# Tiles taken in pairs in the softmax loop, and a depthwise filter laid out on 128 partitions

## The chip, the cores and the metric

One Trainium2 chip, one core. The metric is the device time of one launch in microseconds (us): the time before is 2568.77 us, the median of three runs (2567.49 to 2574.01). TensorE is called PE, VectorE DVE, ScalarE ACT, GpSimd POOL and SyncE SP, as in the profile.

## The reference, cut to what matters

Four images (B = 4) of 96 channels and 64x64 pixels, float32, go through four residual layers. The change touches layer 0 and the hand-over from layer 2 to layer 3. Layer 0 is a softmax attention on group-normalised pixels, with 3 heads of 32 channels, and a 5x5 depthwise filter of v beside it:

```python
kv = einsum('oc,bchw->bohw', kv_w, x)              # k, v: 3 heads x 32 channels x 4096 pixels
q_samp = einsum('oc,bchw->bohw', q_w, x_samp)      # x_samp: mean over 2x2 pixels, 1024 points
lepe = conv_general_dilated(v, lepe_w, (1, 1), [(2, 2), (2, 2)], feature_group_count=C) + lepe_b
attn = softmax(einsum('bhdn,bhdm->bhnm', k, q_samp) * scale, axis=-2)      # over the 4096 pixels
distribution = einsum('bhdn,bhnm->bhdm', v, attn)
...                                                # 3x3 neighbourhoods weighted with a softmax over 9
out = einsum('oc,bchw->bohw', proj_w, out + lepe) + proj_b
```

Layer 1 is a 3x3 convolution, layers 2 and 3 have an attention and a feed-forward part; in layer 3 the attention part is a Fourier transform over the 4096 pixels between two linear maps (`h = x @ w1`, ..., `y @ w2`).

## The kernel before, in words

An outer loop takes one image after the other. For each image eight phases run one after the other, each a block in which the engines have instruction streams of their own, written out by hand and tied by semaphores; between two phases all engines meet. `group_norm_phase`, `attention_phase` and `distribute_phase` are layer 0, then follow group norm, `conv_phase`, `norm_ffn_phase` (layer 2), `spectral_phase` and `norm_ffn_phase` (layer 3).

`attention_phase` has two parts.

The front part projects the normalised image into k (8 chunks of 512 pixels), q (2 chunks) and v (8 chunks, channels first, and again 8 groups `t`, pixels first). ACT copies each product out as f16 (`high`), DVE makes the f16 remainder of k and q (`rest`), and SP stacks the parts for each head by DMA into `m.ks` and `m.qs`. As soon as the stacks of head 0 have landed, the search for the maximum of each softmax column starts. It needs 192 max products of 128x512 (L452), 64 for each head; eight of them, one per pixel chunk, make up one group M with 128 query points. Of the eight results DVE reduces three straight from PSUM (chunks 0, 3 and 6, L575), ACT copies five to f16 (L523), and DVE folds those five (L582, L584, L585). Such products are issued between the v and t projections, 68 in all before the loop.

The loop part has 96 tiles T (3 heads x 32 tiles of 128 pixels). For each tile PE makes the scores in two products (L499, `slot(T)`, two slots of two PSUM banks), ACT takes the exponential (L544), and PE weighs: for two tiles together eight products of 32 columns in four column groups (L466), four of them beside each tile. Beside each of the first 62 tiles stand two more max products, in banks 6 and 7, so that each must wait until the product two before it has been read. At the last tile of a head the row of maxima of the next head is turned by PE (L478, `turn_row`) and copied by ACT (L527). DVE puts the depthwise filter into the gaps: 25 taps x 4 slabs of 16 rows = 100 pieces of 96x1024 (L267, L268), each adding one tap to one slab; 84 in the loop, three for every four tiles while max products are about, and 16 in `distribute_phase`.

`distribute_phase` is a pipeline over eight groups of rows: logits (L682), masked and shifted by DVE, exponentials on ACT, scaled by POOL (L819), turned (L705), and summed up in PSUM on top of the projection of the filter's output (L714).

Where layer 2 ends, `lay` (L1207) lets ACT write the normalised image to `m.xn` in pixel order, 512 pixels at a time, and in `spectral_phase` `lift` (L1437) takes every 32nd pixel of it as stationary operand:

```python
xt = m.xn[0:CA, :].rearrange("p (i q) -> p q i", q=PB)
ins = pe.matmul(hidden_bank(g)[:, r * H2:(r + 1) * H2], xt[:, 2 * g + r, :], m.w1a[:, :],
                start=True, stop=True)
```

## Time and profile before

| | |
|---|---|
| median of three runs | 2568.77 us (2567.49 to 2574.01) |
| the profiled execution, its own time | 2567.86 us |
| its span in the profile | 2566.6 us |
| busy: PE / DVE / ACT / POOL | 2125.8 / 1758.8 / 1340.8 / 163.2 us |
| mean granted clock of PE | 0.878 of full speed |
| set-up until the first image's normalisation | 0 to 63.4 us |
| image 1: front of attention / loop / distribute and group norm | 63.4 to 133.7 / to 334.3 / to about 395 us |

The table is read from the top: the span is 1.3 us shorter than the execution's own time, so a change of the span is a change of the time. The four images run the same code; each takes some 625 us of the span, and the first is used for the close view. Busy shares are means over phases that have different limits.

### The profile page before, as it was taken

The page shows a single profiled execution, that of the slowest core. Times are in us where ns is not written, and L with a number is a line of the kernel's source. Part 1 is how long each engine was busy: PE and PEld are TensorE (multiplying, and loading weights), DVE is VectorE, ACT ScalarE, POOL GpSimd, SP SyncE. Part 2 cuts the span into 40 slices and gives each one's busy share as a digit, 9 for nine tenths or more (in the row PEclk, how much of TensorE's full clock was granted, in tenths as well). Part 3 has the DMA queues.
Part 4 walks back from the last instruction along what each step waited for, and adds up shares of the span by engine and source line. Part 5 has one row for each costly group of instructions (what it writes and reads, how often), then busy time and mean ns, then how long its engine had stood idle before and what let it go on. Part 6 is the DMA issues. An engine that isn't in the chain of part 4 may idle for free. (4 is left out here: it accounts for less than half of the span.)

```text
span 2566.6 us, 33305 instructions
## 1 busy us (share of the span) xinstructions
PE 2125.8 (83%) x12104; PEld 1191.4 (46%) x12104; DVE 1758.8 (69%) x2880; ACT 1340.8 (52%) x2632; POOL 163.2 (6%) x201
## 2 busy tenths in 40 slices
PE   0988978899689896889868889798986889779896
PEld 0422155589332214559824222566872321356795
DVE  3778975645668888475476888837647789865556
ACT  0577642535467763254446775425554677434464
POOL 1000010200100001030010000111001000011101
PEclk9789978888779998889876999798987799889887
DMA  5300000000130000000021000000013000000001
GB/s 160 71 1 1 1 1 1 1 1 1 51 71 1 1 1 1 1 1 1 26 58 39 1 1 1 1 1 1 1 32 91 1 1 1 1 1 1 1 1 50
DMA packets 14662, 43.24 MB, mean 17 GB/s; under 512 B 4950, under 2 KB 6583, under 8 KB 13848
## 3 DMA queue, kind: packets, MB, share of 16 engines
q1 hardware_dynamic: 14492, 41.01, 6.1%
q8 instruction: 102, 1.67, 0.3%
q14 instruction: 68, 0.56, 0.1%
HBM read 22.91 MB, written 6.29 MB: 11 GB/s over the span
## 5 line engine op out<-in xcount | busy, mean ns | idle before, releaser
L268 DVE SCALAR_TENSOR_TENSOR arena<-arena,lepew 96x1024 f32<-96x1024 f32 x384 | 475.0, 1273 | 0.0
L544 ACT ACTIVATE arena<-ps 128x1024 f32<-128x1024 f32 x384 | 392.5, 1022 | 73.5 <-PE ps L499 69.9
L466 PE MATMUL ps<-arena 128*32 128x512 f32 x1536 | 410.8, 615 | 1.9 <-DVE arena L605 1.5
L466 PE MATMUL ps<-arena,ones 128*32 128x512 f32 x1536 | 410.7, 615 | 0.0
L523 ACT ACTIVATE arena<-ps 128x512 f16<-128x512 f32 x480 | 277.8, 597 | 161.7 <-PE ps L452 161.3
L452 PE MATMUL ps<-arena,query_stack 96*128 96x512 f16 x768 | 271.1, 439 | 70.6 <-DVE partial_max L575 62.5
L575 DVE TENSOR_REDUCE partial_max<-ps 128x1 f32<-128x512 f32 x288 | 196.5, 687 | 164.8 <-PE ps L452 159.4
L499 PE MATMUL ps<-query_stack,arena 97*128 97x512 f16 x768 | 238.1, 392 | 5.6 <-ACT query_stack L527 5.6
L452 PEld LDWEIGHTS ps<-arena,query_stack 96*128 96x128 f16 x768 | 66.2, 107 | 364.5 <-DVE partial_max L575 193.7
L499 PEld LDWEIGHTS ps<-query_stack,arena 97*128 97x128 f16 x768 | 65.8, 100 | 173.9 <-issue 122.0
L1107 PE MATMUL ps<-centering,x_image 96*128 96x96 f32 x768 | 122.0, 312 | 25.7 <-DVE arena L1269 16.9
L1107 PEld LDWEIGHTS ps<-centering,x_image 96*128 96x128 f32 x768 | 116.9, 226 | 56.7 <-DVE arena L1269 39.2
L884 PE MATMUL ps<-arena,conv_high 128*96 128x512 f16 x288 | 117.8, 409 | 26.7 <-DVE arena L963 26.7
L466 PEld LDWEIGHTS ps<-arena 128*32 128x32 f32 x1536 | 56.3, 109 | 170.4 <-issue 110.3
L1337 POOL TENSOR_TENSOR x_image<-x_image,arena 96x512 f32<-96x512 f32 x64 | 75.8, 1187 | 737.9 <-DVE arena L1298 737.9
L1472 PE MATMUL ps<-arena,dft_second 128*128 128x192 f32 (+1 forms) x528 | 122.6, 354 | 0.0
L886 PE MATMUL ps<-arena,conv_low 128*96 128x512 f16 x288 | 116.7, 405 | 0.0
L937 ACT ACTIVATE arena<-ps 128x96 f32<-128x96 f32 x128 | 30.3, 251 | 161.7 <-PE ps L897 161.7
L799 ACT ACTIVATE arena<-arena,row_values 128x102 f32<-128x102 f32 x128 | 47.0, 369 | 122.9 <-DVE row_values L747 122.9
L819 POOL TENSOR_TENSOR arena<-arena,row_values 128x408 f32<-128x408 f32 x32 | 27.7, 867 | 1263.4 <-DVE row_values L754 1263.4
L1223 ACT ACTIVATE arena<-ps 128x1536 f16<-128x1536 f32 x64 | 92.9, 1452 | 21.5 <-PE ps L1142 19.1
L1472 PEld LDWEIGHTS ps<-arena,dft_second 128*128 128x128 f32 (+1 forms) x528 | 96.5, 204 | 12.3 <-issue 8.0
(198 smaller groups left out, 3857.1 us busy)
## 6 DMA issues: line engine op xcount, KB each, us to landing
arena<-arena SPq DMA_DIRECT2D x72, 128.0 KB, 2.3
arena<-in_x SPq DMA_DIRECT2D x20, 384.0 KB, 6.1
x_image<-in_x SPq DMA_DIRECT2D x4, 1536.0 KB, 9.3
out<-x_image SPq DMA_DIRECT2D x16, 384.0 KB, 3.0
dft_second<-in_tf SPq DMA_DIRECT2D x1, 3168.0 KB, 17.6
query_stack<-arena SPq DMA_DIRECT2D x36, 64.0 KB, 2.0
idft_first<-in_ui SPq DMA_DIRECT2D x1, 2112.0 KB, 16.2
arena<-in_ffw SPq DMA_DIRECT2D x4, 144.0 KB
```

What stands on the lines that cost most here:

```text
L268: return dve.scalar_tensor_tensor(out=dst, in0=src, scalar=m.lepew[:, tap:tap + 1], in1=dst, op0=ALU.mult, op1=ALU.add)
L452: pe.matmul(mbank(k), m.qs[0:C, h, mt * 128:(mt + 1) * 128], m.ks[0:C, h, ch * CH:(ch + 1) * CH], start=True, stop=True).then_inc(s["max_m ...
L466: ins = pe.matmul(acc(c, g), w, m.e[:, (2 * r + g % 2) % 4, c * CH:(c + 1) * CH], start=rr == 0, stop=rr == NT // 2 - 1)
L499: ins = pe.matmul(slot(T)[:, c * CH:(c + 1) * CH], m.ks[0:C + 1, h, t * 128:(t + 1) * 128], m.qs[0:C + 1, h, c * CH:(c + 1) * CH], start=T ...
L523: act.activation(m.mx[:, M % 2, i, :], mbank(k), ACT.Copy).then_inc(s["copied"], 1)
L544: act.activation(m.e[:, T % 4, :], slot(T), ACT.Exp).then_inc(s["exped"], 1)
L575: dve.tensor_reduce(m.pmax[:, M, 1 + i:2 + i], mbank(k), AX.X, ALU.max).then_inc(s["reduced"], 1)
L884: pe.matmul(conv_bank(j), m.conv_a[:, tap, :], stack_a[:, r0:r1, 1 + dx:1 + dx + HW], start=tap == 0, stop=False)
L886: pe.matmul(conv_bank(j), m.conv_b[:, tap, :], stack_b[:, r0:r1, 1 + dx:1 + dx + HW], start=False, stop=False)
L1107: ins = pe.matmul(centre_bank(n)[:, r * C:(r + 1) * C], chunk(g)[:, r * 128:(r + 1) * 128], m.center, start=True, stop=True)
L1223: act.activation(up16[g % 2], up_banks, ACT.Copy).then_inc(s["up"], 1)
L1472: ins = pe.matmul(out[:, i * H2:(i + 1) * H2], m.tf[rows, k, i0:i0 + 2 * R], g[t % 3][rows, i * H2:(i + 1) * H2], start=False, stop=i == l ...
```

## The change

It has four parts.

1. **Pairs.** The loop is over 48 pairs of tiles. For a pair PE issues the four score products together, then two max products, then all eight weighing products of the pair before, then two more max products; ACT puts its copies behind the first and the second exponential. There are 72 max products ahead of the loop (`EARLY`, nine whole groups M, all in four banks) and 120 beside the first 30 pairs. In the first eight groups M, DVE reduces two results (chunks 0 and 4) and folds six, afterwards three and five as before. The fold is cut in two (`fold_halves`, `finish`), with the filter pieces and the reductions placed between. The first row of maxima goes to bank 2.
2. **Front.** The order of projections is k, four v, q, four v, t, with eight banks for k. klo moves from `m.lepe` to `m.tiles`, where the exponentials will be, so PE waits for all k stacks before the loop.
3. **Filter on 128 partitions.** `m.vp` holds four slabs of 20 rows with their halos (POOL copies them, two instructions), and three DMAs bring the last slab in three groups of 32 channels to partitions 96 to 127 beside the first three slabs. The filter has 25 x 3 = 75 pieces of 128x1024, 69 in the loop and 6 in `distribute_phase`. The pieces of the third slab come last, each waiting for the one before. The projection of the filter's output takes three products instead of one for the last two of eight groups.
4. **Hand-over.** `lay` writes `m.xn` so that the 128 pixels that one `lift` takes lie together.

In the loop, PE's row before the change, one tile with its max products (L452 max product, L499 score, L466 weighing):

```order
L452 MATMUL ps<-arena,query_stack 128x512 x2
L499 MATMUL ps<-query_stack,arena 128x512 x2
L466 MATMUL ps<-arena 32x512 x2
L466 MATMUL ps<-arena,ones 32x512 x2
L452 MATMUL ps<-arena,query_stack 128x512 x2
```

The same place after the change, one pair (L492 max product, L502 score, L518 weighing):

```order
L502 MATMUL ps<-query_stack,arena 128x512 x4
L492 MATMUL ps<-arena,query_stack 128x512 x2
L518 MATMUL ps<-arena 32x512 x2
L518 MATMUL ps<-arena,ones 32x512 x2
L518 MATMUL ps<-arena 32x512 x2
L518 MATMUL ps<-arena,ones 32x512 x2
L492 MATMUL ps<-arena,query_stack 128x512 x2
```

The scores of two tiles now stand together, and so do the weighing products, with the max products in twos between the two sorts.

DVE at the same place before, one group M (L575 reduction from PSUM, L582 to L585 the fold, L268 a filter piece):

```order
L575 TENSOR_REDUCE partial_max<-ps 128x1
L268 SCALAR_TENSOR_TENSOR arena<-arena,lepew 96x1024
L575 TENSOR_REDUCE partial_max<-ps 128x1
L268 SCALAR_TENSOR_TENSOR arena<-arena,lepew 96x1024
L575 TENSOR_REDUCE partial_max<-ps 128x1
L582 TENSOR_TENSOR arena<-arena 128x1024
L584 TENSOR_TENSOR arena<-arena 128x512 x2
L585 TENSOR_REDUCE partial_max<-arena 128x1
L268 SCALAR_TENSOR_TENSOR arena<-arena,lepew 96x1024
```

And after (L635 reduction, L645 first half of the fold, L653 and L654 its rest, L275 filter):

```order
L275 SCALAR_TENSOR_TENSOR arena<-arena,lepew 128x1024 x2
L645 TENSOR_TENSOR arena<-arena 128x1024
L635 TENSOR_REDUCE partial_max<-ps 128x1 x2
L653 TENSOR_TENSOR arena<-arena 128x512 x2
L654 TENSOR_REDUCE partial_max<-arena 128x1
L635 TENSOR_REDUCE partial_max<-ps 128x1
```

Three filter pieces beside a group M have become two (three in three of the groups), and the piece no longer stands between every two reductions.

The diff, cut to its core:

```diff
-FILTER_PIECES = 25 * HW // SLAB
-FILTER_LATER = 16
+SLABS = HW // SLAB
+HALO = SLAB + 4
+WIDE = SLABS - 1
+FILTER_PIECES = 25 * WIDE
+FILTER_LATER = 6
...
 def filter_place(p):
-    half, q = p // (FILTER_PIECES // 2), p % (FILTER_PIECES // 2)
-    return q // 2, 2 * half + q % 2
+    return (p // 2, p % 2) if p < 50 else (p - 50, 2)
+
+def filter_before(p):
+    return p - 2 if p < 50 else p - 1
...
+    src = vp_slabs(m)[:, slab, dy:dy + SLAB, dx:dx + HW]
+    dst = m.lepe.rearrange("p (s a b) -> p s a b", s=WIDE, b=HW)[:, slab]
...
+    khi, klo = (v.bitcast(F16) for v in (m.lepe[0:C, 0:N // 2], m.tiles[0:C, NQ:NQ + N // 2]))
+    LEAD = NCH
+    EARLY = NM + LEAD
+    PER_PAIR = 4
+    def reducers(M):
+        return (0, 4) if M < MT else (0, 3, 6)
...
+        b = 4 + k % 4 if k < EARLY else 6 + k % 2
+        return m.ps[:, b * CH:(b + 1) * CH]
...
+    groups = ks + vs[:4] + [("q", j) for j in range(NQ // CH)] + vs[4:] + [("t", j) for j in range(NT // 4)]
+    banks = [g if g < 12 else g - 8 if g < 14 else (g - 14) % 4 for g in range(len(groups))]
+    banks[8:12] = range(4)
+    def early(g):
+        i = g - (len(groups) - EARLY // NCH)
+        return range(NCH * i, NCH * (i + 1)) if i >= 0 else ()
+    def beside(r):
+        k = EARLY + PER_PAIR * r
+        return list(range(k, k + PER_PAIR)) if k < HEADS * NM else []
+    EXTRA = (7, 17, 27)
... SP
+            sp.wait_ge(s["halos"], 2)
+            for j in range(WIDE):
+                sp.dma_start(vp[C:128, j], vp[THIRD * j:THIRD * j + THIRD, WIDE]).then_inc(s["wide"], 16)
... PE
+            for r in range(PAIRS):
+                h, rr = r // PER_HEAD, r % PER_HEAD
+                last = rr == PER_HEAD - 1 and h + 1 < HEADS
+                score(2 * r)
+                score(2 * r + 1)
+                if last:
+                    turn_row(h + 1, min(EARLY + PER_PAIR * r, HEADS * NM) - 1)
+                if not last:
+                    for k in beside(r)[:2]:
+                        max_product(k)
+                if r > 0:
+                    weigh(r - 1)
+                if last and beside(r):
+                    pe.wait_ge(s["row"], h + 2)
+                for k in beside(r)[0 if last else 2:]:
+                    max_product(k)
+            weigh(PAIRS - 1)
... DVE
+            for r in range(PAIRS):
+                h, rr = r // PER_HEAD, r % PER_HEAD
+                mine = [k for k in beside(r) if by_dve(k)]
+                M = (EARLY + PER_PAIR * r) // NCH
+                if rr == 0 and h > 0:
+                    close_sums(h - 1)
+                if not mine:
+                    if r == (HEADS * NM - EARLY) // PER_PAIR:
+                        finish(HEADS * MT - 1)
+                    filters(2)
+                elif r % 2 == 0:
+                    reduce_chunk(mine[0])
+                    finish(M - 1)
+                    reduce_chunk(mine[1])
+                    filters(1)
+                else:
+                    filters(2 if r in EXTRA else 1)
+                    fold_halves(M)
+                    reduce_chunk(mine[0])
... POOL
+            pool.tensor_copy(vp[0:C, 1:SLABS, 0:2, :], vp[0:C, 0:WIDE, SLAB:SLAB + 2, :]).then_inc(s["halos"], 1)
+            pool.tensor_copy(vp[0:C, 0:WIDE, SLAB + 2:HALO, :], vp[0:C, 1:SLABS, 2:4, :]).then_inc(s["halos"], 1)
... distribute_phase
+                    if g < WIDE * SLAB // RPC:
+                        pe.matmul(bank(6 + g % 2, C), m.proj, m.lepe[0:C, g * CH:(g + 1) * CH], start=True, stop=False)
+                    else:
+                        for j in range(WIDE):
+                            w = SLAB * HW * j + CH * (g - WIDE * SLAB // RPC)
+                            pe.matmul(bank(6 + g % 2, C), m.projx[C:128, j, :], m.lepe[C:128, w:w + CH],
+                                      start=j == 0, stop=False)
...
-                for _ in range(3 if i < G - 2 else 0):
+                for _ in range(1 if i < G - 1 else 0):
... norm_ffn_phase, spectral_phase
-                act.activation(m.xn[0:C, g * CH:(g + 1) * CH], turn_bank(n), ACT.Copy).then_inc(s["laid"], 1)
+                by_column = m.xn[0:C, :].rearrange("p (q i) -> p i q", q=LOW)
+                act.activation(by_column[:, rows * g:rows * (g + 1), :],
+                               turn_bank(n).rearrange("p (i q) -> p i q", q=LOW), ACT.Copy).then_inc(s["laid"], 1)
...
-    xt = m.xn[0:CA, :].rearrange("p (i q) -> p q i", q=PB)
+    xt = m.xn[0:CA, :].rearrange("p (q i) -> p q i", q=PB)
```

## Rows read from the trace of the kernel before

**Rows 1.** The page, part 2: PE's granted clock in 40 slices, in tenths.

```profile
PEclk9789978888779998889876999798987799889887
```

**Rows 2.** Busy time by stretch, image 1: us, PE, PEld, DVE, ACT, POOL, PEclk, DMA.

```profile
82.90:133.60 50.70, 44.74 (x148) 23.83 (x148) 35.16 (x60) 30.09 (x56) 0.00 (x0) 0.61 0.30 70
...
334.30:372.00 37.70, 24.98 (x132) 19.33 (x133) 33.09 (x39) 11.31 (x48) 2.60 (x3) 0.64 0.00 0
```

**Rows 3.** Timeline, PE alone, one part of the loop: start, us, instruction [idle before].

```profile
160.62 0.60 PE L499 MATMUL ps<-query_stack,arena 97*128 97x512 f16 x2
161.14 0.62 PE L466 MATMUL ps<-arena 128*32 128x512 f32 x2
...
162.14 0.39 PE L452 MATMUL ps<-arena,query_stack 96*128 96x512 f16 x1
163.41 0.39 PE L452 MATMUL ps<-arena,query_stack 96*128 96x512 f16 x1 [0.88 <-DVE partial_max L575]
163.64 0.60 PE L499 MATMUL ps<-query_stack,arena 97*128 97x512 f16 x2
```

**Rows 4.** Timeline, DVE alone, the same place.

```profile
161.48 1.27 DVE L268 SCALAR_TENSOR_TENSOR arena<-arena,lepew 96x1024 f32<-96x1024 f32 x1
162.68 0.68 DVE L575 TENSOR_REDUCE partial_max<-ps 128x1 f32<-128x512 f32 x1
```

**Rows 5.** Busy time in the stretch of one whole group M.

```profile
163.41:172.33 8.92, 8.04 (x48) 1.87 (x49) 7.69 (x11) 6.75 (x9) 0.00 (x0) 1.00 0.01 2
```

**Rows 6.** Timeline, PE, a tile of the loop without max products.

```profile
327.49 0.60 PE L499 MATMUL ps<-query_stack,arena 97*128 97x512 f16 x2
...
329.03 0.60 PE L499 MATMUL ps<-query_stack,arena 97*128 97x512 f16 x2
```

**Rows 7.** Timeline, PE, the turned row between heads 0 and 1.

```profile
206.44 1.53 PE L478 MATMUL ps<-identity,neg_max 128*1 128x128 f32 x8 [2.59 <-DVE neg_max L590]
```

**Rows 8.** Timeline, PE, the front's last projections, and the loop's first score.

```profile
119.63 1.86 PE L360 MATMUL ps<-wv,x_normed 96*128 96x96 f32 x8
121.28 1.91 PE L452 MATMUL ps<-arena,query_stack 96*128 96x512 f16 x4
122.99 1.86 PE L360 MATMUL ps<-wv,x_normed 96*128 96x96 f32 x8
...
133.66 0.59 PE L499 MATMUL ps<-query_stack,arena 97*128 97x512 f16 x1 [1.19 <-ACT query_stack L527]
```

**Rows 9.** Timeline, PE, in the distribute phase.

```profile
351.93 1.10 PE L705 MATMUL ps<-identity,arena 128*102 128x128 f32 x4 [5.54 <-POOL arena L819]
...
360.86 1.09 PE L705 MATMUL ps<-identity,arena 128*102 128x128 f32 x4 [4.79 <-POOL arena L819]
...
371.59 1.03 PE L682 MATMUL ps<-pooled,x_normed 96*128 96x102 f32 x8
...
381.31 1.02 PE L714 MATMUL ps<-arena,proj 96*96 96x512 f32 x2
```

**Rows 10.** Timeline, DVE, three filter pieces in the distribute phase.

```profile
361.05 3.67 DVE L268 SCALAR_TENSOR_TENSOR arena<-arena,lepew 96x1024 f32<-96x1024 f32 x3
```

**Rows 11.** Timeline, PE, the lift and the product after it.

```profile
542.92 1.98 PE L1437 MATMUL ps<-w1a,x_normed 97*128 97x192 f32 x8
544.73 1.91 PE L1449 MATMUL ps<-dft_first,arena 128*96 128x128 f32 x16
```

**Rows 12.** Timeline, PE, the second transform, products of 192 columns too.

```profile
597.85 0.81 PE L1472 MATMUL ps<-arena,dft_second 128*128 128x192 f32 x4
598.50 0.33 PE L1469 MATMUL ps<-bias_parts,bias_rows 96*128 96x384 bf16 x1
```

**Rows 13.** Groups by line and form, ACT: count | busy us, mean ns | idle before.

```profile
L1546 ACT ACTIVATE arena<-ps 96x512 f32<-96x512 f32 x60 | 62.3, 1052 | 1.5 <-PE ps L1484 1.5
...
L1207 ACT ACTIVATE x_normed<-ps 96x512 f32<-96x512 f32 x32 | 18.3, 583 | 2.3 <-PE ps L1118 2.3
```

**Rows 14.** The page, part 6: DMA issues, count, KB each, us to landing.

```profile
arena<-arena SPq DMA_DIRECT2D x72, 128.0 KB, 2.3
```

More of the change, by code:

```diff
@@ L341, in project @@
         kind, j = groups[g]
-        if g >= 4:
-            pe.wait_ge(s["rest"] if g - 4 < len(kq) else s["high"], g - 3)
+        before = [i for i in range(g) if banks[i] == banks[g]]
+        if before:
+            released(pe, before[-1])
         xc = m.xn[0:C, j * CH:(j + 1) * CH]
@@ new lines, in _ @@
+            pe.wait_ge(s["high"], len(groups))
+            turn_row(0, EARLY - 1)
+            pe.wait_ge(s["ones"], 16)
+            for h in range(HEADS):
+                pe.wait_ge(s[f"qstack{h}"], 16 * 3)
+                for half in range(2):
+                    pe.wait_ge(s[f"kstack{h}{half}"], 16 * 3)
+            for r in range(PAIRS):
[11 more added lines that the diff above has]
+                if last and beside(r):
@@ L637, in _ @@
+            filters(HERE)
             close_sums(HEADS - 1)
             dve.wait_ge(s["filtered"], HERE)
+        @block.gpsimd
+        def _(pool):
+            pool.wait_ge(s["high"], max(g for g, (kind, _) in enumerate(groups) if kind == "v") + 1)
+            pool.tensor_copy(vp[0:C, 1:SLABS, 0:2, :], vp[0:C, 0:WIDE, SLAB:SLAB + 2, :]).then_inc(s["halos"], 1)
+            pool.tensor_copy(vp[0:C, 0:WIDE, SLAB + 2:HALO, :], vp[0:C, 1:SLABS, 2:4, :]).then_inc(s["halos"], 1)
     ph.clear()
@@ L987, in _ @@
             norm(0)
[L988 to L989 removed]
+            for i in range(STRIPS):
+                if i + 1 < STRIPS and i > 0:
                     norm(i + 1)
```

275 lines of the change are left out of this document (133 added, 142 removed).

## The prediction

> **What bounds the kernel now.** I began with the page's clock line [rows 1]: PE's granted clock is between 0.7 and full in every slice, so stretches at half speed (1.2 GHz) recur in each image and must be told from stretches at 2.4 GHz before any product is costed. Then busy time by stretch for image 1. In the front, PE is busy 44.74 of 50.7 us at a mean clock of 0.61 while DVE is busy only 35.16; in the distribute phase DVE leads with 33.09 of 37.7 us [rows 2]. So the front is set by PE at half clock, the distribute phase by DVE.
>
> The loop (133.7 to 334.3 us in the table, 200.6 us, the largest part of an image) needed the timeline. With max products PE runs at full clock and never rests, except at one place in each group M: the first max product goes at 162.14, the second only at 163.41, idle 0.88 us "<-DVE partial_max" [rows 3]. Undisturbed, products follow every 0.21 us (half of the 0.43 us that four products in 1.71 us at half clock show in [rows 8]), so 1.05 us are lost. What made DVE late is in its own row: a filter piece of 1.27 us begun at 161.48, and the reduction behind it only at 162.68 [rows 4]. The next such place is 172.33, so one group M takes 8.92 us, in which PE is busy 8.04, DVE 7.69 and ACT 6.75 us [rows 5]. Without the loss it would be 7.87 us, or 1.97 a tile. Where max products have run out, a tile takes 1.54 us (327.49 to 329.03) [rows 6], and PE is the bound.
>
> **The change part by part**, for one image, then times four.
>
> *The loop.* Two things fall away. First, switching: from the first score of a tile to its first weighing product go 0.52 us (160.62 to 161.14) [rows 3] for two products worth 0.43, so one change between the two sorts costs 0.09 to 0.10 us. A pair has two such changes where two tiles had four: 0.2 us a pair. The bounds are nothing (the gap belongs to each product) and 0.3. I take 0.2. Second, the wait: each product that DVE must read now has a whole weighing block between it and the one that needs its bank, or is followed by no filter piece. DVE's work for a group drops by one piece: 7.69 - 1.22 = 6.5 us (three pieces in a row take 3.67 [rows 10]), ACT's stays at 6.75. PE needs 7.87 - 2 x 0.2 = 7.47. So PE leads; walking the rows through one group, the last reduction of an odd pair ends about 0.2 us after PE wants its bank. I take 7.7 us a group (bounds 7.47 and 8.92).
> - 15 groups x 7.7 = 115.5 us. Three of them hold a third piece: 1 us each, 3.
> - 18 pairs without max products: 2 x 1.54 - 0.2 = 2.88 us, together 51.8. DVE has two pieces of 1.27 plus a short hop there, since the third slab's pieces hang on each other, some 2.7 us: covered, but closely.
> - The turned rows: now PE waits 2.59 us for the maxima and turns for 1.53 [rows 7], and falls to half clock. The new order closes the maxima a pair earlier. I take 1 us each for two rows.
> - `close_sums` of head 0 stands first in DVE's pair, ahead of reductions and filter, and waits for weighing; PE's max products queue behind: 2.5 us.
> - Start at half clock 3.5 us, and the last pair's weighing 1.8 us.
>
> Sum 180.1 us against 200.6: -20. (The same count of before, 15.5 x 8.92 + 34 x 1.54 plus rows and start, comes out 4 us too high, so the count is not too kind.) The new wait for all k stacks in front of the loop, and the three slab DMAs behind them on SP, cost nothing: a copy within SBUF lands in 2.3 us [rows 14], and some 40 us of max products cover the queue. Uncovered, the three would cost 3 to 7 us once an image. POOL's halo copies fall where DVE waits for the stacks.
>
> *The front.* A t projection takes 1.65 us (119.63 to 121.28), a max product 0.43 [rows 8], at half clock. Now the eight v projections are done before q's stack lands, and nine groups M follow: 8 x 0.43 = 3.4, then eight of 1.65 + 3.4 = 5.06: 44 us from 82.9, to 127; as some of it runs at full clock, I take 126. The last maxima no longer pass through two banks: turning, row and first score come 4.4 us later, at 130.4, against 133.66 [rows 8]. -3.3 us. Bounds 0 and -9 (full clock, DVE as the bound at some 4.2 us a group).
>
> *Distribute.* DVE drops ten pieces, 12.2 us. PE gets it only in part. PE waits 5.54 and 4.79 us on POOL, which waits for DVE, before the first two turns [rows 9]. By hand the first turn comes 4.5 us earlier, the second 6.5 us. From the second turn on PE has no gap to the stage's end, first at half clock, then at full (the logits at 371.59 take 1.03 us [rows 9]); I move this whole run, its rise included, 6.1 us forward. The filter's projection costs 0.86 us a product (1.02 less the last one's tail [rows 9]) and two groups take three: +3.5 us on an unbroken PE. Together -2.6 (bounds -6 and +3).
>
> *Hand-over.* Eight lift instructions take 1.81 us (542.92 to 544.73), 0.226 each [rows 11]; four of the same 192 columns in the second transform, with packed operands, 0.65, 0.163 each [rows 12]. With 64 in an image: -4.0, bounded by 0; I take -3.8. The Trainium skill, "TensorE: Matmul & The Clock Gate", section "Step-by-step: what each phase is for", says that loading weights goes by column count; by that alone the spacing of the pixels would be free and this gain nil. The trace gives 0.226 and 0.163 for equal columns, which speaks against it. In return ACT writes with a stride. A write of 512 with a stride takes 1.052 us in `leave`, the packed `lay` 0.583 [rows 13]: +0.47 each; eight in an image, most beside other work, three or so in the chain at the phase's end: +1.5 (bounds 0 and 3.8). The Trainium skill, "SBUF — State Buffer", section "Door 1: The DMA port swizzle", says SBUF is read and written in lines of 16 bytes and leaving a line costs; the write rows agree.
>
> Sum per image: -20 - 3.3 - 2.6 - 3.8 + 1.5 = -28.2; four: -112.8; one more large load in set-up +0.6. From the profiled execution's 2567.86 us: 2455.7. It lies 0.9 us under the median, so 2456.
>
> **The rivals.**
> - *Another wait takes the old one's place* (0.12). DVE or ACT, in order, still meets PE once a group, and M stays at 8.92 us. For: only 0.7 us of slack on ACT and 1 on DVE, and ACT now has copies between two exponentials of a pair. Against: in the trace both are well under 8.92. Of the loop's 20 us, 8 are left (rows turned and start): -16.2 an image, 2504 us.
> - *The front runs at full clock* (0.13). For: denser max products, and [rows 2] shows a mean above half. Against: in [rows 8] PE works without a gap and is still at half clock. DVE bounds at 4.2 a group: 6 us less an image, 2432.
> - *The lift gains nothing* (0.08), load by columns: 15 us more, 2471.
> - *The added work eats it* (0.03): DVE's freed time isn't on the path and PE's extra products and ACT's strided writes cancel the rest: about 2567.
> - *Slower: the loop falls to half clock* (0.04). Place: the groups M. If PE's short waits now come at each block's edge and the clock drops, a group costs 7.5 us more; from 28.2 / 7.5 = 3.8 of 15 groups on the kernel is slower. At seven: 24.3 us an image, 2665. Against: the granted clock of [rows 5] is 1.00, with PE's loss in the group.
>
> **The numbers.** 0.60 for the forecast, 2456, by itself 2430 to 2485. The whole range, 2425 to 2500, leaves out the unchanged waits (0.12), the cancelled gain and the slower case: 0.19. Faster by over 0.3% (about what a measurement can tell from no change, 8 us): 0.93; same 0.03; slower 0.04.
>
> **What would show it.** Right: the distance of two group M starts in the loop near 7.7 us, the wait of L492 on DVE small; loop near 180 us; pairs without max products 2.88 us; first score about 67 us after normalisation starts in image 1; lift 0.163 apart; `lay` 1.05 us. Wrong: M at 8.9; idle PE before L502 for ACT; clock under 1 in the loop; pieces of 128 partitions taking longer than 1.27 us (each extra tenth costs DVE 7 us an image); the tail of the distribute phase longer than 3.5 us through the three-fold products.

## The result, and the profile after

The changed kernel takes 2401.91 us (median of four runs, 2401.03 to 2410.01) against 2571.39 us (2567.49 to 2574.23) for the kernel before on the same chip: a ratio of 0.9349, 95% interval 0.9323 to 0.9374. The forecast was 2456 us with a range of 2425 to 2500. The sign was right; the gain was 169 us where 113 were expected. The profiled execution took 2401.03 us, its span is 2399.7 us and its mean granted clock 0.899 (0.878 before). Here and below medians are over all runs of a kernel, while the ratios leave out three slow runs, one each of best1, loop_start_filler and best1_again, that lay over 1.5% above the fastest of their kernel.

To see where the time went, both spans were cut at the same instructions of each image: DVE's first normalisation, the first score product, the end of ACT's last `close_sums`, the first convolution product, the first `lift`, the first product of the second transform (`second`), and the first product of the last one (`last`, L1595), with the inverse transform between these two. Sums over four images, in us:

| stretch | before | after | difference | forecast |
|---|---|---|---|---|
| front of the attention | 272.5 | 237.8 | -34.7 | -13.2 |
| loop | 804.9 | 709.1 | -95.8 | -80 |
| distribute phase and norm, to the convolution | 258.0 | 246.1 | -11.9 | -10.4 |
| convolution to lift (holds `lay`) | 494.6 | 496.6 | +2.0 | +6 |
| lift to second transform | 130.3 | 117.8 | -12.5 | -15.2 |
| second transform to `last` (the inverse transform) | 250.8 | 238.9 | -11.9 | 0 |

The rest is -2.8 behind `last` and +0.7 in set-up; all together -166.9, as the spans have it.

The loop first. One group M in the changed kernel, in the view of busy time by stretch (us, then PE, PEld, DVE, ACT and POOL busy, granted clock, DMA share, GB/s); it answers to [rows 5]:

```profile
141.44:148.94 7.50, 7.50 (x52) 2.14 (x49) 6.51 (x10) 6.45 (x9) 0.00 (x0) 1.00 0.00 0
```

PE is busy all of the 7.50 us at full clock, where it was busy 8.04 of 8.92. The PE timeline of its second pair (weighing rows left out) has none of the waits that [rows 3] showed:

```profile
145.57 1.03 PE L502 MATMUL ps<-query_stack,arena 97*128 97x512 f16 x4
146.55 0.60 PE L492 MATMUL ps<-arena,query_stack 96*128 96x512 f16 x2
...
148.94 0.61 PE L492 MATMUL ps<-arena,query_stack 96*128 96x512 f16 x2
149.38 1.03 PE L502 MATMUL ps<-query_stack,arena 97*128 97x512 f16 x4
```

The stops that are left stand in the three groups with a third filter piece (1.14 us), around the turned row, and at `close_sums`. In image 1:

```profile
155.24 0.60 PE L492 MATMUL ps<-arena,query_stack 96*128 96x512 f16 x2 [1.14 <-DVE partial_max L635]
...
181.62 1.03 PE L530 MATMUL ps<-identity,neg_max 128*1 128x128 f32 x8
...
191.33 0.60 PE L492 MATMUL ps<-arena,query_stack 96*128 96x512 f16 x2 [1.42 <-DVE partial_max L635]
...
198.35 0.61 PE L492 MATMUL ps<-arena,query_stack 96*128 96x512 f16 x2 [1.26 <-DVE partial_max L635]
```

The row is turned without a wait, in 1.03 us at full clock; before there were 2.59 us of wait and 1.53 of turning [rows 7].

The front is the surprise. Stretches of image 1:

```profile
82.00:86.00 4.00, 2.71 (x10) 0.81 (x8) 0.69 (x1) 2.32 (x5) 0.99 (x2) 1.00 0.40 97
...
90.00:94.00 4.00, 3.31 (x18) 1.76 (x18) 3.90 (x7) 3.75 (x9) 0.00 (x0) 1.00 0.67 156
98.00:102.00 4.00, 3.39 (x21) 1.95 (x21) 3.90 (x8) 3.73 (x9) 0.00 (x0) 1.00 1.09 280
110.00:114.00 4.00, 3.39 (x19) 1.83 (x18) 3.90 (x7) 3.73 (x9) 0.00 (x0) 1.00 0.00 0
118.00:122.00 4.00, 2.39 (x10) 1.07 (x11) 1.44 (x4) 1.88 (x2) 0.00 (x0) 0.59 0.00 0
122.00:126.00 4.00, 3.57 (x9) 1.11 (x8) 2.28 (x5) 3.43 (x5) 0.00 (x0) 0.50 0.00 0
```

The granted clock is 1.00 until the row is turned, and DVE, busy 3.90 of 4, is the bound: a group takes 3.70 us, not 5.06. Image 2 of the same execution is the front that was forecast:

```profile
667.60:671.60 4.00, 4.00 (x10) 1.30 (x8) 1.37 (x2) 2.90 (x5) 0.00 (x0) 1.00 0.52 119
671.60:675.60 4.00, 2.62 (x9) 0.91 (x9) 1.38 (x2) 2.62 (x6) 0.99 (x2) 0.93 0.55 129
675.60:679.60 4.00, 4.00 (x15) 2.42 (x14) 1.56 (x2) 2.75 (x7) 0.00 (x0) 0.50 0.78 178
...
707.60:711.60 4.00, 4.00 (x13) 1.79 (x13) 3.00 (x5) 3.20 (x7) 0.00 (x0) 0.50 0.00 0
```

Here the clock falls to half at 675 and stays, with PE busy without a gap. Its timeline gives the last wait before that, and the group of 5.06 us (677.26 to 682.33):

```profile
672.93 2.88 PE L492 MATMUL ps<-arena,query_stack 96*128 96x512 f16 x8 [1.15 <-DMA query_stack<-arena]
675.61 1.86 PE L401 MATMUL ps<-wv,x_normed 96*128 96x96 f32 x8
677.26 3.62 PE L492 MATMUL ps<-arena,query_stack 96*128 96x512 f16 x8
680.67 1.86 PE L401 MATMUL ps<-wv,x_normed 96*128 96x96 f32 x8
682.33 3.62 PE L492 MATMUL ps<-arena,query_stack 96*128 96x512 f16 x8
```

From normalisation to first score the four images take 57.2, 67.0, 57.0 and 56.7 us; before they took 70.3, 66.7, 67.9 and 67.6. The fall in the kernel before is seen in the same view; it answers to the mean of 0.61 in [rows 2]:

```profile
94.00:98.00 4.00, 3.62 (x17) 1.60 (x16) 3.83 (x7) 3.88 (x8) 0.00 (x0) 1.00 1.10 257
98.00:102.00 4.00, 2.75 (x18) 2.11 (x18) 2.83 (x6) 2.24 (x5) 0.00 (x0) 0.88 0.61 143
102.00:106.00 4.00, 4.00 (x15) 2.45 (x14) 3.30 (x6) 2.67 (x5) 0.00 (x0) 0.50 0.00 0
```

Between full and half stands this row of PE, the same kernel:

```profile
100.40 0.39 PE L452 MATMUL ps<-arena,query_stack 96*128 96x512 f16 x1 [1.25 <-DVE partial_max L575]
```

Waits of 0.9 to 1.3 us for DVE come several times in such a front (in image 2 at 724.82, 733.28, 738.37 and 742.59, and there the clock falls only at the last). In the changed kernel the waits for DVE in the front of image 1 are 0.49 to 0.51 us in each group, up to the last.

The distribute phase went as forecast in its sum, but not in its parts. The first two turns now wait 0.95 and 2.41 us for POOL, instead of 5.54 and 4.79 [rows 9]. These two, and the tail:

```profile
310.00 1.09 PE L788 MATMUL ps<-identity,arena 128*102 128x128 f32 x4 [0.95 <-POOL arena L908]
...
316.54 1.09 PE L788 MATMUL ps<-identity,arena 128*102 128x128 f32 x4 [2.41 <-POOL arena L908]
...
338.93 2.81 PE L802 MATMUL ps<-arena,proj_thirds 32*96 32x512 f32 x6
341.67 1.11 PE L807 MATMUL ps<-arena 102*96 102x128 f32 x8
342.72 4.23 PE L802 MATMUL ps<-arena,proj_thirds 32*96 32x512 f32 x6
346.88 2.02 PE L807 MATMUL ps<-arena 102*96 102x128 f32 x8
```

The first three-fold product takes 2.74 us up to the next row, the second 4.16, and the one behind it runs at half clock.

### The profile page after: what moved, and what is told of

Its sections match the earlier page's. It is cut to its first block and busy times, and to the rows that moved or that the text cites. A ratio compares the mean times of both kernels' runs of the same rounds, so it can differ in the third digit from the quotient of the medians.

```text
span 2399.7 us, 33378 instructions
## 1 busy us (share of the span) xinstructions
PE 2026.8 (84%) x12136; PEld 1175.2 (49%) x12136; DVE 1633.8 (68%) x2748; ACT 1340.8 (56%) x2664; POOL 166.5 (7%) x209
## 5 line engine op out<-in xcount | busy, mean ns | idle before, releaser
L592 ACT ACTIVATE arena<-ps 128x1024 f32<-128x1024 f32 x384 | 386.4, 1025 | 58.4 <-PE ps L502 55.3
L518 PE MATMUL ps<-arena 128*32 128x512 f32 x1536 | 371.1, 605 | 0.0
L518 PE MATMUL ps<-arena,ones 128*32 128x512 f32 x1536 | 371.1, 605 | 0.0
L275 DVE SCALAR_TENSOR_TENSOR arena<-arena,lepew 128x1024 f32<-128x1024 f32 x288 | 357.8, 1279 | 2.6
L492 PE MATMUL ps<-arena,query_stack 96*128 96x512 f16 x768 | 247.8, 412 | 47.0 <-DVE partial_max L635 36.6
L635 DVE TENSOR_REDUCE partial_max<-ps 128x1 f32<-128x512 f32 x256 | 176.7, 690 | 107.1 <-PE ps L492 104.3
L502 PE MATMUL ps<-query_stack,arena 97*128 97x512 f16 x768 | 204.9, 390 | 4.8 <-ACT query_stack L577 4.8
L492 PEld LDWEIGHTS ps<-arena,query_stack 96*128 96x128 f16 x768 | 64.0, 102 | 259.6 <-DVE partial_max L635 99.5
L518 PEld LDWEIGHTS ps<-arena 128*32 128x32 f32 x1536 | 73.3, 110 | 195.4 <-issue 186.9
L502 PEld LDWEIGHTS ps<-query_stack,arena 97*128 97x128 f16 x768 | 70.2, 99 | 140.1 <-ACT arena L592 55.8
L1564 PE MATMUL ps<-arena,dft_second 128*128 128x192 f32 (+1 forms) x528 | 115.9, 340 | 0.0
L1218 PE MATMUL ps<-arena,w2q 128*96 128x512 fp8e5 x192 | 68.5, 476 | 44.5 <-DVE arena L1381 44.3
```

The costliest lines, as they stand in the source:

```text
L275: return dve.scalar_tensor_tensor(out=dst, in0=src, scalar=w, in1=dst, op0=ALU.mult, op1=ALU.add)
L492: pe.matmul(mbank(k), m.qs[0:C, h, mt * 128:(mt + 1) * 128], m.ks[0:C, h, ch * CH:(ch + 1) * CH], start=True, stop=True).then_inc(s["max_m ...
L502: ins = pe.matmul(slot(T)[:, c * CH:(c + 1) * CH], m.ks[0:C + 1, h, t * 128:(t + 1) * 128], m.qs[0:C + 1, h, c * CH:(c + 1) * CH], start=T ...
L518: ins = pe.matmul(acc(c, g), w, m.e[:, (2 * r + g % 2) % 4, c * CH:(c + 1) * CH], start=rr == 0, stop=rr == PER_HEAD - 1)
L592: act.activation(m.e[:, T % 4, :], slot(T), ACT.Exp).then_inc(s["exped"], 1)
L635: dve.tensor_reduce(m.pmax[:, M, 1 + i:2 + i], mbank(k), AX.X, ALU.max).then_inc(s["reduced"], 1)
```

## The experiments

Stretches are those of the table. The kernel before ran beside each set, on the same chip, with medians of 2571 to 2574 us; the sets ran on different chips, so kernels of different sets are compared by their ratios to it.

### Parts undone or done alone

**handover_only**: the kernel before with part 4 alone (the write of `lay` and the view of `lift`).

> The kernel before, with part 4 alone (ACT's strided lay, packed lift). Theory: a lift product comes down from 0.226 to 0.163 us and the strided write costs 0.47 us each, of which little is in the chain: 9 to 11 us faster in all, about 2560. Rival (weights load by column count only): the lift keeps its 0.226 us, the strided writes cost up to 6 us: about 2577.

Measured: 2551.09 us (2538.49 to 2563.26), ratio 0.992, 0.9892 to 0.9948, so about 20 us of gain (13 to 28 by the interval), where 9 to 11 were expected. The rival, a lift that keeps its 0.226 us, is out. Lift to second transform 112.8 us in four images instead of 130.3. The lift's spacing is the forecast 0.163: eight in 1.30 us (540.47 to 541.77), answering to [rows 11]. The mean load of a stationary operand in this line fell from 313 to 199 ns.

```profile
540.47 1.47 PE L1440 MATMUL ps<-w1a,x_normed 97*128 97x192 f32 x8
541.77 3.66 PE L1452 MATMUL ps<-dft_first,arena 128*96 128x128 f32 x32
```

One thing more came with it. The inverse transform, from the second transform on, took 56.7 us at full clock in one of the four images, against 62.8 in the others. In the three profiles with the old hand-over (before and two below) none of 12 images has it; in the 13 profiles with the new one 33 of 52 do. Two rows of the kernel after, images 1 and 2:

```profile
515.90:578.40 62.50, 59.30 (x402) 54.73 (x402) 39.28 (x82) 39.56 (x71) 0.00 (x0) 0.90 0.00 1
1112.20:1169.00 56.80, 53.60 (x402) 49.65 (x402) 39.29 (x82) 39.58 (x71) 0.00 (x0) 1.00 0.00 1
```

The same instructions, with the same two waits of 0.78 and 0.79 us ahead of them, differ by 5.7 us, the clock's. Both waits stand in the kernel before too in the stretch where its clock falls there. The full clock has a price further up: in all 33 of those images the lift began with 5.4 to 6.3 us at half clock, and in none of the 19 others with the new hand-over did it (there it was at most 4.5 us, or 6.6). In the changed kernel lift and inverse transform together take 87.1 us in images 2 and 4, against 92.0 and 90.3 in images 1 and 3. Why the two go together was not tried.

**pairs_old_filter**: the changed kernel with the filter back on 96 partitions, three pieces a group and 16 in the distribute phase.

```diff
-                    filters(2 if r in EXTRA else 1)
+                    filters(3 if r in EXTRA else 2)
```

> The kernel after, with the filter as before: 100 pieces on 96 partitions, 84 in the loop and 16 in the distribute phase, single product for each group's filter output, no halos and slab DMAs. A group M has three pieces again. Theory (the paired order gives the wait back by itself, by a weighing block between a reduction and the product that needs it): a group M takes 8.0 to 8.3 us, so 8 to 12 us an image more than the kernel after, and 3 more in the distribute phase: 2445 to 2465. Rival (one piece less for DVE is what pays): a group M takes 8.9 us again, 21 us an image more: about 2500.

Measured: 2479.65 us (2467.48 to 2499.74), ratio 0.9679, 0.9633 to 0.9726: between the two, and above the theory's 2465. The loop takes 192.2 us, and a group 8.69:

```profile
159.10:167.79 8.69, 7.55 (x48) 2.14 (x48) 7.70 (x10) 6.54 (x9) 0.00 (x0) 1.00 0.00 0
```

With pairs but the old filter PE still waits 1.14 us for DVE in each group, and 2.33 to 2.46 in those with an extra piece. The pairs alone are worth 9.0 of the loop's 24 us.

**before_fewer_pieces**: the counterpart, single tiles but two pieces a group. It leaves out 15 of the 100 filter pieces.

```diff
-    HERE = FILTER_PIECES - FILTER_LATER
+    HERE = 69
...
-                    for _ in range(T % 4 != 3 if k else 1 + (T % 8 == 0)):
+                    for _ in range(T % 4 < 2 if k else 1 + (T % 8 == 0)):
```

> The kernel before, with two filter pieces for four tiles beside max products instead of three (the one behind the fold is gone), 69 pieces in the loop and 16 in the distribute phase; 15 of the 100 pieces are left out, so the filter's output is incomplete. The order of tiles stays single. Theory W (the wait of 1.05 us in each group M is DVE's third piece, and the pairs are worth little: with pairs but three pieces a group takes 8.69 us, with single tiles and three 8.92, with pairs and two 7.50): the group falls to about 7.9 us, the loop to 201 - 16 = 185 us, 2571 - 64 = 2507, range 2500 to 2520. Rival P (order and count only work together, since in the single order a reduction still stands behind a piece or behind the fold): the group stays above 8.5 us, the loop above 194, 2545 or more.

Measured: 2512.71 us (2506.86 to 2517.71), ratio 0.9762, 0.9714 to 0.981. Theory W holds. The loop takes 186.4 to 187.7 us and a group 7.87, with PE never idle, which is the 7.87 "without the loss" of the prediction:

```profile
155.51:163.38 7.87, 7.87 (x52) 1.93 (x49) 6.49 (x9) 6.65 (x10) 0.00 (x0) 1.00 0.01 2
```

From there to 7.50 is what pairing saves once the wait is gone: 0.37 us a group, 0.19 a pair, where the prediction took 0.2. So the two parts nearly add up to the loop's 24 us: fewer pieces 13.9 us a loop, pairs 9.0 by themselves or, with the wait gone, about 10.

**one_of_three**: the changed kernel with one product of 32 channels instead of three for the last 16 rows; two thirds of the channels are left out there.

> The changed kernel, but the projection of the filter's output for the last 16 rows takes one product of 32 channels instead of three; two thirds of the channels are left out there. It prices the three-fold products of the distribute phase, put at 3.5 us an image in the prediction. If they stand on an unbroken PE, the phase (61.5 us to the convolution) falls by 3.5 to 58.0 us and the whole by 14, from 2402 to 2388. If they lie beside waits for DVE, nothing moves: 2398 to 2408.

Measured: 2399.87 us (2395.18 to 2410.31), ratio 0.9347, 0.9294 to 0.9401. The whole hardly moved, but the stage did: 55.8 to 56.4 us instead of 61.5, 5.3 an image and not 3.5. In its profile two fronts instead of one ran at half clock (66.2 and 67.0 us), and convolution to lift took 508.8 us for 496.6: 22 us in stretches whose instructions the edit leaves alone. That only the moment at which they begin made the difference is an inference. The 1.8 us above 3.5 are the clock: in the changed kernel it falls in the second group of three-fold products although PE is busy throughout.

```profile
338.90:341.70 2.80, 2.80 (x8) 0.90 (x7) 1.14 (x2) 0.60 (x1) 0.00 (x0) 1.00 0.00 0
341.70:342.70 1.00, 1.00 (x9) 0.87 (x8) 0.00 (x0) 0.00 (x0) 0.00 (x0) 1.00 0.00 0
342.70:344.80 2.10, 2.10 (x5) 0.83 (x5) 1.44 (x2) 0.00 (x0) 0.00 (x0) 0.80 0.00 0
344.80:346.90 2.10, 2.10 (x4) 0.30 (x2) 0.00 (x0) 0.00 (x0) 0.00 (x0) 0.50 0.00 0
```

With single products it stays at 1.00 up to PE's last product of the stage, which ends at 343.1:

```profile
341.00:343.10 2.10, 2.10 (x11) 1.14 (x10) 1.44 (x2) 0.00 (x0) 0.00 (x0) 1.00 0.00 0
```

It then falls at 344.0, the moment at which it falls in the changed kernel too; there PE still has 4.9 us of work. In all 40 images of the ten profiles with the three-fold products the clock falls before PE's last product ends; in the 20 images of the five with the old filter it falls 2.9 us or more behind it.

### What keeps the front at full clock

At first there were two candidates: fewer reducers, so that DVE keeps up, or the new order with whole groups of products.

**front_three**: three reducers in the front too (`return (0, 3, 6)`).

> The kernel after, with three reductions and five copies in the first eight groups M too. Theory D (DVE's shorter turn keeps PE dense and so at full clock in the front): the front falls to half clock in all four images, 67 us each from normalisation to first score: 2432. Theory O (the order, with all v projections ahead of the max products, keeps it there): fronts stay at full clock in three images and a group goes by DVE's 4.3 us instead of 3.7: about 2420.

Measured: 2392.53 us (2388.28 to 2402.62), ratio 0.9304, 0.9278 to 0.9331. Not slower, although both theories had 2420 us or more. A group takes 4.03 us, PE waits twice in it, 0.42 and 0.46 us, and the clock stays up in three images. Theory D falls. In image 2 it falls after the wait for q's stack and comes back after 20 us.

**front_old_order**: the order k, q, v, t with its banks, and the products spread in pairs as before.

```diff
-    groups = ks + vs[:4] + [("q", j) for j in range(NQ // CH)] + vs[4:] + [("t", j) for j in range(NT // 4)]
+    groups = ks + [("q", j) for j in range(NQ // CH)] + vs + [("t", j) for j in range(NT // 4)]
...
-        return range(NCH * i, NCH * (i + 1)) if i >= 0 else ()
+        pairs = [0] * 13 + [3, 3, 3, 3, 3, 2, 3, 3, 3, 2, 3, 2, 3]
+        return range(2 * sum(pairs[:g]), 2 * sum(pairs[:g + 1]))
```

> The kernel after, with the old order of projections (k, q, v, t) and the max products spread from the fourth v projection on, two reducers kept. Theory O: the front falls to half clock in all images, some 67 us each: 2432 or more. Theory D: it stays at full clock as in the kernel after: 2400 to 2408.

Measured: 2378.07 us (2375.92 to 2383.44), ratio 0.9265, 0.9238 to 0.9292. Theory O falls as well, and the kernel is faster than the changed one: all four fronts take about 57 us. Part 2's new order cost time rather than saving it. Of the 25 us between the two profiles the fronts are 10, namely image 2's, and the inverse transforms 12, which the edit leaves alone. The old order is not free of falls: in a second profile of this kernel (front_old_again, below) PE waits 2.03 us for q's stack in image 2 and the clock falls, but it is back at 669.6, and that front takes 57.4 us. In image 2 of the kernel before it falls and comes back in the same way, from 718.8 to 722.2.

```profile
666.20:669.60 3.40, 3.40 (x8) 1.01 (x7) 1.16 (x3) 2.71 (x6) 0.00 (x0) 0.50 0.91 205
```

What was left is a third edit, common to these two kernels, that I had taken for a detail of part 1: the fold is cut in two, so that DVE reads a bank between its halves. Two kernels test it from both sides.

**split_fold_front**: the kernel before with only the front's fold split.

```diff
+                if k % NCH == 0:
+                    reduce_chunk(k)
+                    dve.wait_ge(s["copied"], M * 5 + 4)
+                    link(dve.tensor_tensor(v[:, 0:2, :], v[:, 0:2, :], v[:, 2:4, :], ALU.max))
+                    return
+                reduce_chunk(k + 1)
...
                 for k in early(g)[::2]:
-                    max_step(k)
+                    front_step(k)
```

> The kernel before, with one edit in the front: DVE's fold of a finished group M no longer stands whole (2.9 us) between the reduction of chunk 0 and that of chunk 3; its first instruction stays there, the other three come behind chunk 3. Order of projections, banks and number of reducers are those of before. Theory F (in the front PE falls to half clock at a single wait for DVE of 0.9 to 1.25 us behind the whole fold, as at 100.40, where the wait is 1.25 us and the clock half from the next stretch on; after the change the waits are 0.3 to 0.5 us): the waits for DVE shrink to about 0.45 us, three or four fronts stay at full clock and cost about 60 us each instead of 66.7 to 70.3, together 25 to 32 us less: 2540 to 2550. Rival G (the new order of projections, the eight banks for k and the whole groups M at the end are what keeps the clock): fronts fall as before, 2563 to 2579. Nothing outside the front should move by either.

Measured: 2546.06 us (2531.68 to 2552.75), ratio 0.9889, 0.9829 to 0.9949. The fronts take 60.3, 58.8, 58.9 and 58.9 us, 35.6 less together, and hold the clock through their max products, the last few aside:

```profile
93.40:97.40 4.00, 2.89 (x18) 1.65 (x16) 3.90 (x8) 3.05 (x7) 0.00 (x0) 1.00 1.06 248
97.40:101.40 4.00, 3.60 (x25) 2.37 (x24) 3.90 (x9) 3.88 (x9) 0.00 (x0) 1.00 0.98 225
105.40:109.40 4.00, 3.42 (x23) 2.53 (x24) 3.90 (x8) 2.79 (x6) 0.00 (x0) 1.00 0.00 0
```

In its midst one wait of 1.11 us is left (at 95.57), and the clock survives it, as it does the 1.2 to 1.5 us for q's stack at the start; it falls behind a wait of 1.53 us near the end. The others ahead of that are 0.46 us at most. So a gain of the front's size comes from moving three DVE instructions alone. The median moved by 27 us (13 to 44 by the interval), less than the fronts' 35.6, with the inverse transforms of the profile 6 us longer than in the one of before.

**whole_fold_front**: the changed kernel with the front's fold whole again.

```diff
                 if M > 0:
                     fold_halves(M - 1)
-                reduce_chunk(mine[1])
-                if M > 0:
                     finish(M - 1)
-                for k in mine[2:]:
+                for k in mine[1:]:
```

> The changed kernel, with the opposite edit in the front: the fold of a group M stands whole between DVE's first and second reduction, as before the change. All else stays. Theory F: DVE's work for a group is the same 3.7 us, but PE's wait comes in one piece of about 1.1 us a group instead of 0.5; in at least three images the clock falls to half and the front takes 66 to 68 us (as image 2 does now) instead of 57: 2402 + 3 x 10 = 2432, range 2420 to 2440. Rival G (order and banks hold the clock): fronts stay as they are, 2396 to 2408.

Measured: 2410.73 us (2402.28 to 2418.29), ratio 0.9367, 0.9314 to 0.942. The fronts take 61.4, 62.8, 67.4 and 67.5 us, 21 more than in the changed kernel, as theory F wants, but only 9 show in the median. A group grew from 3.70 to 4.28 us and PE's wait in it from 0.51 to 0.75 us; that costs about 4 us a front at full clock, as in image 1. That wait is shorter than the 1.1 I expected, and the clock fell in the midst of such waits in image 2 alone; in images 3 and 4 it fell at the start, at the wait for q's stack.

That left two possible causes in one picture, so each was taken away from the other. **q_wait_filled** is the changed kernel with a product in the wait for q's stack; **whole_fold_q_filled** the same with the whole fold.

```diff
+                if k == 0:
+                    pe.wait_ge(s["rest"], NCH)
+                    pe.matmul(m.ps[0:C, 7 * CH:8 * CH], m.wv[:, :], m.xn[0:C, 0:CH], start=True, stop=True)
```

> The changed kernel, with one f32 product of 96x512 (0.86 us) that nothing reads, placed in PE's wait of 1.15 us for q's stack. If that wait drops the clock, all four fronts now take 56.7 to 57.5 us and none 66 to 67: the profiled sum of fronts 227 to 229 us against 237.8, the whole about 2392 (2386 to 2400). If the clock falls for another reason, one front in four is still at 66 to 67 us and the time stays at 2398 to 2410.

> whole_fold_front with the same filling product. Its four fronts took 61.4, 62.8, 67.4 and 67.5 us; in the last two the clock fell at the wait for q's stack, in the second later, among waits of 0.75 us for DVE behind the whole fold. If 0.75 us in each group are enough to drop the clock, at least two fronts still pass through half clock (62 to 68 us) and the sum is above 253 us. If only the long wait at the start did it, all four take about 61.4 us, the sum 245 to 247, and the period of a group is 4.28 us without a stretch at half clock.

q_wait_filled: 2386.33 us (2383.0 to 2390.56), ratio 0.9276, 0.9247 to 0.9305. All four fronts keep full clock from that wait to the turned row (57.2, 56.9, 56.8, 56.6 us). The wait is now about 0.30 us, and the stretch of image 2 that had 0.93 and then 0.50 reads:

```profile
663.50:667.50 4.00, 3.57 (x11) 0.92 (x9) 1.12 (x2) 2.58 (x5) 0.99 (x2) 1.00 0.47 113
667.50:671.50 4.00, 3.66 (x20) 2.04 (x20) 2.48 (x5) 4.00 (x10) 0.00 (x0) 1.00 0.86 195
```

whole_fold_q_filled: 2403.63 us (2384.39 to 2413.86), ratio 0.9313, 0.926 to 0.9365. Fronts of 64.4, 64.5, 60.8 and 60.6 us: in two images the clock fell among waits of 0.75 us, in image 1 at about 101 us, and then held at half to the front's end.

```profile
94.20:98.20 4.00, 3.11 (x16) 1.48 (x15) 3.42 (x6) 3.15 (x8) 0.00 (x0) 1.00 0.92 222
98.20:102.20 4.00, 3.15 (x15) 1.67 (x15) 3.44 (x6) 2.93 (x8) 0.00 (x0) 0.79 0.95 229
102.20:106.20 4.00, 4.00 (x15) 2.64 (x14) 2.62 (x6) 2.61 (x6) 0.00 (x0) 0.50 0.59 137
```

Either wait can drop the clock by itself, neither does so each time. Over all profiles in the new order the clock fell right behind the wait for q's stack in 7 of 20 fronts without the filling product and in none of 8 with it; it fell among waits of 0.75 us in 3 of the 6 whole-fold fronts that had entered them at full clock, and among waits of 0.51 us in none of 12. The sum, 250.3, is under the 253 that I had set: a fall late in the front costs less.

### A version that beats both

**best1**: front_old_order with products that nothing reads in three waits: one f32 product while q's stack lands, five f16 products while PE waits for the row of maxima, five while ACT copies it. The first of these stands ahead of the wait and is issued whether PE will wait there or not.

> The changed kernel with the old order of projections (as in front_old_order, 2378), and products that compute nothing needed where PE waits at the front's edges: one f32 product of 0.86 us in the wait of 1.15 us for q's stack, five f16 products (1.08 us) in the wait of 1.43 us for the row of maxima and five in the wait of 1.19 us for ACT's copy of it. Theory: these waits are what drops the clock at 118 us (half until about 129 in image 1) and, by chance of its place, in image 2's front; filled, the loop starts at full clock and saves 3 to 4 us an image: 2378 - 14 = 2364, range 2358 to 2370. Rival: the clock falls all the same, because the turned row's products count for little or the filling ends too early: 2374 to 2384.

Measured: 2390.86 us (2367.3 to 2414.22), ratio 0.9326, 0.9253 to 0.94. The profiled loops took 174.0 us each instead of 177.2, but the runs spread over 47 us. Three kernels side by side took it apart: **front_old_again** (no filling), **loop_start_filler** (only the ten products around the turned row) and **best1_again** (all three).

> The changed kernel with the old order of projections once more, unchanged from front_old_order, as the yardstick for the two runs with filling products on the same chip. Its last result was 2378.1 us (2375.9 to 2383.4). Expected: 2370 to 2390.

> front_old_order with filling products at the loop's start alone: five f16 products while PE waits for the row of maxima, five while ACT copies it. In best1's profile the clock stayed full there and a loop took 174.0 us instead of 177.2. Theory: 12 to 13 us less than front_old_again, about 2365. Rival: what the loops gain is given back in the stages behind, whose clock (the inverse transform at 56.8 or 62 to 64 us an image) turns out worse in some executions, so that the median is not under that of front_old_again (best1 had 2367.3 in its profile and 2391 in its median).

> best1 once more, unchanged: with the third filling product in the wait for q's stack. Theory: as loop_start_filler or up to 2 us less, 2362 to 2368. Rival (the wide spread of the first result, 2367 to 2414, belongs to this kernel and not to one chip): a median above 2380 again, spread over 20 us.

- front_old_again: 2378.2 us (2370.79 to 2388.84), ratio 0.9251, 0.9211 to 0.9292.
- loop_start_filler: 2365.51 us (2359.87 to 2403.57), ratio 0.922, 0.9167 to 0.9272.
- best1_again: 2400.12 us (2378.85 to 2423.16), ratio 0.9319, 0.9261 to 0.9377.

The ten products give what they should: the medians differ by 12.7 us, though the intervals of the ratios overlap; the profiled loops by 12.2 us, 3 an image; and the loop starts at full clock, where the changed kernel has 0.59 and 0.50:

```profile
118.30:122.30 4.00, 3.63 (x21) 1.81 (x20) 2.47 (x5) 2.11 (x3) 0.00 (x0) 1.00 0.00 0
122.30:126.30 4.00, 3.02 (x14) 0.87 (x11) 2.96 (x6) 3.99 (x6) 0.00 (x0) 1.00 0.00 0
126.30:130.30 4.00, 4.00 (x27) 1.09 (x25) 2.71 (x5) 3.72 (x6) 0.00 (x0) 1.00 0.02 4
```

With the eleventh the gain is gone again: all six runs of best1_again lie above 2378 us, four of the six of loop_start_filler below 2367 (the other two at 2387 and 2404). In the profile of best1_again fronts and loops are as good (227.6 and 696.2 us against 228.9 and 695.9), but the distribute stretch takes 64.8 us in three of four images instead of 61.5, convolution to lift 506 us instead of 493, and the inverse transforms 6 us more. The edit touches none of these; only the times at which they begin have moved. That this is the reason was read from two profiles and not tried.

## Why the prediction was wrong

The step that failed is the front's: "44 us from 82.9, to 127; as some of it runs at full clock, I take 126". It took the half clock of [rows 8] for a property of this work, because PE was busy there without a gap. The trace of before already had the counter-evidence, in finer stretches than the two that I read: full clock from 90.8 to 101.0 us with the same products, then one wait of 1.25 us, then half. Half clock was what a wait of DVE's making had left behind. The rival "the front runs at full clock" named the outcome, but put a group at 4.2 us, where 3.70 were measured, and gave it 0.13. It also named a cause, denser products, that front_old_order refutes: there the products are spread as before. The cause is the split fold: put into the kernel before, it kept the clock in four fronts of four; taken out of the changed one, it let the clock fall among DVE's waits in three of the six fronts that had entered them at full clock. The wait for q's stack is a second cause in the new order. The front gave 34.7 us instead of 13.2, and gives 45 in q_wait_filled, where that wait is filled.

The loop's mechanism was right and its size off. M came to 7.50, not 7.7: the 0.2 us by which the last reduction was to be late did not appear, and the lower bound of 7.47 was the truth. 15 groups of it are 3.0 us; 18 pairs at 2.82 instead of 2.88 are 1.0. A third piece costs 1.19 instead of 1 and a row's turning 1.03, `close_sums` 1.42 and 1.26 instead of 2.5 together. Loops of 177.3 us stand against 180.1; the other 1.2 us of the 4 an image lie in the rounding of -20.5 to -20 and in the cut, by which the loop before is 201.2 and not 200.6. Of the loop's two causes, one piece less was confirmed alone, with 1.05 us a group. Half the switches gave 0.37 us a group where the wait was gone already; by itself, with the old filter, pairing gave 0.23 (8.92 to 8.69).

The distribute phase came out at -3.0 us an image, forecast -2.6, through two errors that cancel: the three-fold products cost 5.3 us, not 3.5, since the clock falls in them, and what stands before them came earlier by 8.3 us (the sum of 3.0 and 5.3), not 6.1; in image 1 the second turn alone stands 7.2 us nearer to the loop's end. That the sum came out near the forecast is luck.

The hand-over's mechanism was right: 0.163 us a lift instead of 0.226, in a kernel where the operand's spacing is all that changed about it, and `lay` at 1.032 us (32 writes, median) for 1.05. Lift to second transform shrank by 12.5 us here and by 17.5 in handover_only; the difference is a start of the lift at half clock, in three images of four here and in one there. What I left out is the inverse transform behind it, -11.9 us, a term that I put at nothing without a reason: the clock now stays up there in the two images whose lift began at half clock the longest. Filter pieces on 128 partitions take 1.279 us against 1.273 on 96, so that step held; the three slab DMAs and POOL's copies cost nothing that the trace shows.

Of the 54 us between forecast and result, 21.5 are the front's, 16 the loop's, 12 the inverse transform's, and 4 those of the stretch that holds the writes of `lay`; with the new hand-over that stretch took 493 to 509 us from profile to profile, so it does not price the writes. The front was the largest error but not the only one needed: with it alone put right the forecast would have been 2434.5 us, still inside the range.

Open is why the clock, once at half, stays there through more than 30 us of unbroken work in image 2's front, while in the other images it is back 10 to 14 us after it fell at the loop's start, and 7 us after it fell in the inverse transform. The Trainium skill, "TensorE: Matmul & The Clock Gate", section "HAM oscillation — how this bites in real kernels", describes waits for DMA of some 3 to 5 us between short stretches of products, each of which puts the array back to half rate. The traces agree that waits do this, but here 1.15 and 0.75 us were enough, in some images and not in others. Which images fall at the same wait was not predictable from anything in the rows.

## What to carry to other kernels

Before costing work at the clock that it has, find the wait behind which that clock fell: a stretch at half clock may be the after-effect of one wait of a microsecond, and then the price of the wait is the whole stretch. Cut a long block of one engine's work where another engine needs a buffer in its midst; three moved instructions were worth 35 us in the profiled fronts here, and 27 in the median. And judge such edits by stretches of the profile as well as by the median, since later stretches ran at either clock here although their instructions were the same.

## What was not expected of the hardware

- The same wait, 1.15 to 1.2 us for q's stack, was followed by half clock in one image of four (two of four in one_of_three) and by full clock in the others; waits of 0.75 us in each group did it in two images of four of whole_fold_q_filled.
- In image 2's front the granted clock stayed at 0.50 from 675.60 to 711.60 us, with PE busy 4.00 of 4 us in each stretch shown.
- Three products of 32 rows each, twice, with PE never idle, took the clock from 1.00 to 0.80 and 0.50 (342.70 to 346.90 us); with a third of them it stayed at 1.00 to PE's last product.
- Stationary operands of 128 columns whose elements lie 128 bytes apart made a product of 192 columns take 0.226 us; packed ones 0.163.
- With the new hand-over the inverse transform kept full clock (56.7 or 56.8 us instead of 62.5 to 64.3) in exactly those images, 33 of 52, whose lift, some 30 us earlier, had begun with 5.4 to 6.3 us at half clock.
